# Second attention: the inverses' spreading ahead of a query stacking, and the next group's gathers in two pieces after the maxima's rows

## What was changed

Steps 4 to 7 of a group. `inv` of the second pair of the group before moves, on SyncE's queue, ahead of `q1s` of the second new sequence (in the last group it stays where it was); VectorE's part of it keeps its place among VectorE's own work. The two `gather` pieces move from the end of step 5 to the end of step 6 and the first quarter of step 7; so they come after `stack` of step 6 and after `rows4`. No operation is added or taken away.

```diff
         if o == 4:
-            side[0] += [("q1r", t + 1), ("q1s", t + 1)]
-            side[1] += [("q1", t + 2)]
+            side[0] += [("q1r", t + 1)]
+            side[1] += ([("inv", 2 * g - 1)] if g else []) + [("q1s", t + 1), ("q1", t + 2)]
             side[2] += [("q1r", t + 2), ("q1s", t + 2)]
             side[3] += [("q1", t + 3)]
         if o == 5:
             side[0] += [("q1r", t + 3), ("q1s", t + 3)]
-            side[3] += [("gather", 2 * g + 4), ("gather", 2 * g + 5)] if g + 2 < NG else []
     if g:
         n = 2 * (g - 1)
...
-        if o == 4:
+        if o == 4 and g + 1 == NG:
             side[1] += [("inv", n + 1)]
         if o == 5:
             side[1] += [("nd", n + 1)]
...
             side[3] += [("rows4", g - 1)]
+    if g + 2 < NG and o >= 6:
+        side[3 if o == 6 else 0] += [("gather", 2 * g + o - 2)]
```

## The computation

```python
x = x + _L0_xattn_ref(_layernorm(x), mask, ctx, ctx, ...)
x = x + _L0_ffn_ref(_layernorm(x), ...)          # 16 routed experts, top 2, and 2 shared
x = x + _L1_xattn_ref(_layernorm(x), ctx, ...)
x = x + _L1_ffn_ref(_layernorm(x), ...)          # silu(x Wu^T) * (x Wg^T), then Wd

# _L1_xattn_ref
q = rope(heads(Wq x + bq)); k = rope(heads(Wk ctx + bk)); v = heads(Wv ctx + bv)   # 4 kv heads, repeated 4 times
attn = softmax(q k^T / sqrt(8))
out = Wo (attn v) + bo
```

## The kernel as it stood

| what | value |
|---|---|
| time, median of 3 | 743.77 us |
| profiled execution: time, span | 736.97 us, 735.2 us |
| busy share of the span: PE, DVE, ACT, POOL | 75%, 64%, 44%, 36% |
| granted TensorE clock, whole span | 0.863 |
| granted clock from 460 to 480 us, from 560 to 580 us, from 600 to 620 us | 0.56, 0.62, 1.00 |
| eight gathers (L916), first group: start of first, of last | 380.39, 389.32 us |
| eight gathers (L916), second group: start of first, of last | 463.59, 472.53 us |
| the 16 matmuls of one `pv` with `RW,Vs`, at 384.93 and at 396.89 us | 1.07, 1.93 us |
| copy to the maxima's rows (L1917), second and third group | 457.63, 560.24 us |
| TensorE done ahead of the projection, second and third group | 458.4, 561.2 us |
| reciprocal of the sums (L1922), third group | 545.09 us |
| earlier pair, second group: inverses' store, their spreading | 411.31, 412.80 us |
| GpSimd's query splits (L570 to L580) end, second and third group | 455.4, 555.4 us |
| GpSimd's next L958 after the second group's `rows4` | 487.07 us |

### Profiler output for the unedited kernel

One profiled execution on the slowest core, in us unless ns is written; L12 is line 12 of the kernel. 1 busy time (PEld: TensorE's weight loads), 2 busy tenths in 40 slices (PEclk: granted clock), 3 DMA queues, 4 the chain that ended last, 5 costly groups with the idle time before them and its releaser, 6 DMA issues. The chain is left out here.

```text
span 735.2 us, 11855 instructions
## 1 busy us (share of the span) xinstructions
PE 553.4 (75%) x4251; PEld 321.8 (44%) x4251; DVE 469.7 (64%) x1072; ACT 324.2 (44%) x486; POOL 267.0 (36%) x330
## 2 busy tenths in 40 slices
PE   2499999876887767562675876597886888776987
PEld 1277778754566656340231232234332343222544
DVE  2488485575657757579776878356875756871342
ACT  1023663514426566210253545154653548767432
POOL 3003767875400000436472345623553240020523
PEclk9799999976979989875596589589895899999989
DMA  9960511343346768344153104611035200102100
GB/s 265 305 177 29 183 59 54 98 114 128 99 79 141 200 148 215 102 72 70 36 115 66 32 25 87 135 17 46 4 64 108 30 17 31 34 5 37 29 29 29
DMA packets 92796, 64.60 MB, mean 88 GB/s; under 512 B 44081, under 2 KB 86723, under 8 KB 91779
## 3 DMA queue, kind: packets, MB, share of 16 engines
q1 hardware_dynamic: 87827, 54.78, 30.8%
q0 software_dynamic: 4096, 8.69, 4.4%
q10 hardware_dynamic: 816, 0.39, 0.5%
HBM read 31.00 MB, written 20.19 MB: 70 GB/s over the span
## 5 line engine op out<-in xcount | busy, mean ns | idle before, releaser
L1899 DVE TENSOR_REDUCE M<-ps 128x2 f32<-128x512 f32 x256 | 163.7, 683 | 59.1 <-PE ps L1141 58.3
L1080 ACT ACTIVATE RW<-ps 128x1024 f32<-128x1024 f32 x128 | 128.2, 1026 | 148.8 <-PE ps L1141 148.6
L1141 PE MATMUL ps<-RS 128*128 128x128 f16 (+3 forms) x912 | 91.9, 259 | 27.4 <-issue 13.5
L1141 PEld LDWEIGHTS ps<-RS 128*128 128x128 f16 (+1 forms) x912 | 78.2, 125 | 41.4 <-issue 24.4
L1141 PE MATMUL ps<-RW,Vs 128*32 128x256 f32 x1024 | 81.5, 444 | 9.0 <-ACT wqkvo L1100 7.3
L1141 PE MATMUL ps<-RS,RW 48*128 48x256 bf16 (+1 forms) x448 | 57.9, 309 | 23.6 <-DVE M L1899 16.0
L916 POOL DMA_INDIRECT RW<-expert_scratch,pos x32 | 31.0, 970 | 113.1 <-DMA expert_scratch<-RS 104.0
L958 POOL TENSOR_TENSOR RS<-RS,RW 128x512 f16<-128x512 f32 x32 | 36.7, 1157 | 61.2 <-ACT RW L1126 61.2
L1141 PE MATMUL ps<-tmp,xrow 48*128 48x256 bf16 x256 | 31.1, 327 | 31.8 <-DVE M L1899 25.6
L1141 PEld LDWEIGHTS ps<-RS,RW 48*128 48x128 bf16 (+1 forms) x448 | 30.6, 104 | 51.4 <-DVE M L1899 23.2
L1141 PE MATMUL ps<-RW,RS 50*128 50x512 bf16 (+1 forms) x224 | 42.0, 364 | 8.3 <-DVE RS L1736 2.5
(11 more groups left out here) (244 smaller groups left out, 970.1 us busy)
## 6 DMA issues: line engine op xcount, KB each, us to landing
expert_scratch<-RS SPq DMA_DIRECT2D x24, 256.0 KB, 2.9
RW<-in_wg SPq DMA_DIRECT2D x6, 384.0 KB, 6.3
RW<-in_wu SPq DMA_DIRECT2D x6, 384.0 KB, 6.0
RW<-in_w SPq DMA_DIRECT2D x3, 768.0 KB, 7.3
q_scratch<-RS SPq DMA_DIRECT2D x12, 192.0 KB, 2.4
acc<-in_x SPq DMA_DIRECT2D x4, 512.0 KB, 7.5
RS<-in_ctxT SPq DMA_DIRECT2D x8, 256.0 KB, 4.7
RS<-in_ctx SPq DMA_DIRECT2D x4, 512.0 KB, 5.4
```

The source lines that it names most:

```text
L1080: act.activation(PT[:, k, :, :].rearrange("p i k -> p (i k)"), tile("st", n, 2), ACT.Exp, scale=float(HD) ** -0.5)\
L1141: return pe.matmul(out, lhsT, rhs, start=first, stop=last)
L1899: dve.tensor_reduce(M[:, 2 * p + kv // 2, at:at + 2], tile("smax", 2 * n + i).rearrange("p (a b) -> p a b", a=2), AX.X, ALU.max).then_inc( ...
```

## A guess before measuring

All later work was taken to follow TensorE's in-order stream: 18.4 us of stalls + 4 us for the clock = 22 us, less a small rest of the waits, so 743.8 - 21 = 723 us, range 713 to 733 us.

## Measured

New time over old: 0.969, so faster.

| | before | after |
|---|---|---|
| time, median of 4 runs | 741.95 us | 718.33 us |
| ratio to before, 95% interval | | 0.969 (0.964 to 0.974) |
| profiled execution: time, span | 736.97, 735.2 us | 718.50, 716.7 us |
| busy PE, DVE, ACT, POOL | 75, 64, 44, 36% | 76, 66, 45, 37% |
| granted TensorE clock, whole span | 0.863 | 0.885 |

The change makes the kernel 3.1% faster, about 23 us. The ratios here leave out executions that were slow at a lower granted clock: 727.04 us of the changed kernel, 748.21 us of the kernel before, and 737.90 and 742.23 us of the kernel with only the inverses moved. No work was taken away, and the busy times of VectorE (469.7 us before, 469.9 us after) and GpSimd (267.0 and 266.3 us) hardly move. TensorE's falls from 553.4 to 544.4 us for the same 4251 matmuls, as it ran at a higher clock.

A forecast was written before the change was run, and what follows sets the result against it.

The forecast's parts named there:

- The inverses' spreading: Second and third group: TensorE's waits of 4.53 and 3.98 us for GpSimd's multiplication vanish; values land by 453 us.
- The normalisation ahead of the gathers: Second group: variance step comes ahead of eight gathers, removing 5.10 us of wait; gathers fit GpSimd's idle time before 487 us.
- The rows of maxima: First group: with the gathers behind it, the transfer lands before it is needed, removing TensorE's 4.76 us wait.
- The clock: Behind the stalls TensorE runs at half clock some 20 us each time; estimated gain 4 us for the three groups.
- The feared outcome: Inverses' round trip still takes 6 us, query stacking delays the next groups, clock falls elsewhere: about 750 us; no separate chance.

## Looking back

### Why the prediction was right, and which steps missed

Main cause of the result: TensorE, whose in-order stream everything later follows, no longer stands idle for transfers and small GpSimd work that queued behind other things, and in the second and third group it then runs at full clock where it had run at half. From step 6 of the first group to the end the kernel takes 22.4 us less (352.24 us before, 329.87 us after). 16.5 us of stalls are taken away (4.76 to 1.84, and 4.53, 5.10 and 3.98 us to none). The higher clock takes 13.6 us off TensorE's busy time (270.52 to 256.96 us), but 7.7 us of that comes back as other waits, so 5.8 us remain.

- **Whole time.** 723 us was forecast, in a range of 713 to 733 us; 718.3 us was measured. The forecast reckoned 21 us of gain, the ratio of 0.969 makes it 23 us. That the sum came out so close is in part luck: the stalls gave 1.8 us less than was counted in full, and the clock 1.8 us more.
- **The inverses' spreading (forecast 4.53 + 3.98 us of waits).** Right: GpSimd's multiplication starts at 455.72 instead of 462.02 us and TensorE waits in neither group. With the inverses put back alone the kernel took 725.6 us, and TensorE waited 5.5 us in each of the two groups. The way there was slower than forecast: the store was expected at 445 us and started at 447.36 us, and the spreading followed after 3.5 us instead of 1.5 us, with transfers of sums and numerators and one query store issued just ahead of it on SyncE's queue. Its last transfer was issued at 453.6 us, so the values were not there by the forecast 453 us. GpSimd was busy with the query splits until 455.7 us anyway, so it cost nothing. (In the kernel before, the splits of this group end at 454.6 us, not at 455.4 us as was read; nothing hangs on it.)
- **The normalisation ahead of the gathers (forecast 5.10 us).** Right: the variance step starts at 464.28 instead of 474.81 us. With only the second group's gathers put back the kernel took 723.2 us, and the transposes waited 4.2 us. That the gathers fit into GpSimd's idle time missed by a little. The last network now starts earlier too: ScalarE had written the input of GpSimd's first operation for it at 474.5 us (before, at 487 us), and the gathers held that operation until 475.90 us. It cost nothing that shows: GpSimd was idle again for 1.88 us right behind it, and from step 6 to the next group the second group takes 24.60 us and the third, which has no gathers, 24.80 us.
- **The rows of maxima (forecast: they land before they are needed).** This step missed. TensorE still waited 1.8 us, so 2.9 of 4.8 us were gained. Nothing stood ahead of them on GpSimd any more, but six loads of stacked queries had started on SyncE's queue 1.7 us before, and the rows took 6.9 us to land. Holding the gathers back until they had landed left them at 6.3 us; moving the query loads and the store ahead of them away brought 2.7 us and no stall. The delay of the gathers had hidden this: before, the rows were issued 9 us after those loads began and landed in 3.1 us. Taking the rest of the stall away as well brought no gain in time that shows: from step 6 of the first group to the end the kernel took 330.3 instead of 329.9 us. The Trainium skill, "DMA: Bandwidth & Descriptors", "Issuing engines are not separate DMA queues", says that transfers run on the same 16 DMA engines and interleave, whichever engine started them. The trace agrees: the rows were issued by GpSimd and the loads by SyncE, and the rows landed in 6.9 us beside the loads and in 2.7 us without them.
- **The clock (forecast 4 us for the three groups).** Mis-sized. The forecast took half clock for some 20 us behind each stall and little of it as counting. Beyond the stalls the second group gave 4.0 us (13.61 - 9.63), the third 2.0 us (5.94 - 3.98), the first nothing (2.71 against 2.92). In the second group, from its step 6 to the next group, TensorE's busy time fell by 5.9 us (26.41 to 20.47 us; four matmuls of the network took 1.80 us before and 1.02 us after), and 2.0 us came back as other waits, among them 1.12 and 0.70 us for VectorE. In the third group it was 4.0 us less busy time and 2.0 us more of such waits. Between the two, where VectorE's maxima pace the steps, 3.1 us less busy time gave only 0.5 us. In the first group the clock fell with the change as without it (0.50 from 395 to 415 us), even in the kernel without any stall for the rows there. And in the third group the half clock did not come from the stall: it began near 554 us (16 matmuls took 1.93 us at 557.48 us), 7 us ahead of the stall, and ended at 574 us, 9 us behind it. With the inverses alone moved that group has no stall, and the clock was still 0.90 from its step 6 to the next group, against 0.75 before and 1.00 with the whole change. What made it fall there was not tested.

The gain is not the clock alone, as TensorE's idle time fell too, by 8.8 us. Nor did it come from one of the two moves alone: with the inverses alone moved the part from the first group's step 6 to the end took 340.1 us and with the gathers alone 343.2 us, against 352.2 us before and 329.9 us after. The two gains, 12.1 and 9.1 us, make 21.2 of 22.4 us. What the clock would have given with the stalls in place was not tested.

The feared outcome, that the inverses' round trip delays the query stacking and the next groups start late, did not show: from step 0 of the third group to its step 6 the kernel took 64.33 us before and 63.85 us after. The stacking that the inverses now precede did move in the second group: its loads start 4.4 us ahead of the maxima's transposition of step 6 instead of 8.2 us ahead (454.10 and 449.15 us). But it is used only for the next group, from 479 us on, and TensorE does not wait for it.

### What to carry to other kernels

Read an in-order queue's waits by what stands ahead, not by what the wait names: ten microseconds of gathers that nobody needed soon held up one microsecond of work that TensorE needed at once. Move such bulk work behind the small step that the busiest engine asks for next, and add up only the idle stretches that the change really removes. Then look at what the released transfer will run beside at its new time: here it met six loads from another queue, and 1.8 of the 4.8 us of waiting stayed. A higher clock on the busiest engine is worth less than its busy time says where another engine paces it: here 5.8 of 13.6 us.

### What the runs showed of the hardware that was not expected

How long GpSimd's two transfers of 8 KB for step 6 of the first group took to land went with six query loads of 64 to 192 KB on SyncE's queue. Issued within 2 us of the loads' start, they took 5.1 to 8.3 us (medians: 6.9 us with the change, 7.1 us with the gathers alone moved, 6.3 us with the gathers held back, 6.1 us with only the second group's gathers put back). Issued 7 us after the loads' start they took 4.6 to 5.0 us (only the inverses moved), 9 us after it 2.7 to 3.4 us (before), and 2.0 to 3.5 us with the loads moved away. The store of the inverses, on SyncE's queue itself, needed 1.5 us to the start of its spreading with nothing issued in the 4 us before it, 3.2 to 4.1 us behind the numerators' transfers and one query store, and 5.9 to 7.0 us behind the six loads.

The granted clock fell without a long stall: in the kernel without the wait for the rows it was 1.00 from 386 to 396 us and at half by 398.3 us, where TensorE had run steps paced by VectorE and then waited 2.07 us for one maximum.
